# Scaled rows, gamma and the sum to X one tick later; VectorE's steps in another order

### What does this kernel compute?

```python
out = jnp.einsum('ne,end->nd', w_dense, y).reshape(B, S, D)      # two experts per batch
x = x + _layer_norm(out + _layernorm(x), gamma, beta)            # ends the first expert layer
h = _layernorm(x)
norm = jnp.power(jnp.sum(adj, axis=-1) + 1e-06, -0.5)[..., None]
f_hom = jnp.einsum('bnm,bmd->bnd', adj, (h @ theta) * norm) * norm
gate = jax.nn.sigmoid(h @ W_t + b_t)
x = x + jax.nn.elu(gate * f_hom + (1.0 - gate) * (h @ W_h))      # the second convolution
logits = _layernorm(x) @ router_w.T                              # starts the second expert layer
```

### What does the change do?

One lag is added: L_N (scaling by ScalarE, and GpSimd's sum of X and beta) is 2, and every lag behind it grows by one. ScalarE scales before gelu, not behind it. In VectorE's tick the addition of exp's result to X goes from the head to the middle, and steps of different batches alternate. GpSimd takes the third roots a tick later. yb has three buffers for the sum, and oo one.

```diff
--- before.py
+++ after.py
@@ -229,7 +229,7 @@
         ajflat = AJ[:].rearrange("p a t s -> p (a t s)")
         NM = 8
         mn = ajflat.rearrange("p (a t c) -> p a t c", a=NM, t=T)
-        dd, oo = xbeta[:, 2:4], yb[:, 2:4]
+        dd, oo = xbeta[:, 2:4], yb[:, 3]
         W2s = wflat.rearrange("p (e c d) -> p e c d", e=E, c=FC)
         SR = [n * E for n in NTB]
         b2half = [b2flat[:, start * D:end * D] for start, end in of_b]
@@ -331,7 +331,7 @@
         PS_LOGITS, PS_LOAD, PS_INDEX, PS_HOT, PS_B1, PS_DENSE = range(1, 7)
         IN_PROBS, IN_INDEX, IN_HOT, IN_WEIGHT, IN_DENSE, IN_DENSE_T, IN_DONE = range(1, 8)
 
-        L_Y, L_SUM, L_X2, L_ZT, L_PR, L_HOM, L_O = 1, 1, 2, 3, 4, 4, 5
+        L_Y, L_SUM, L_N, L_X2, L_ZT, L_PR, L_HOM, L_O = 1, 1, 2, 3, 4, 5, 5, 6
         GROUP = 4
         ALONE = (B - L_O) // GROUP * GROUP
         LAST_GELU = B - 1
@@ -342,8 +342,8 @@
             exp_at[first + GROUP - 1 + L_O + 1] = [(first, GROUP)]
             for m in range(first, first + GROUP):
                 x3_at[m + GROUP + L_O + 1] = [m]
-        exp_at[LAST_GELU + 1] = [(ALONE, GROUP)]
-        for m in range(ALONE + GROUP, B):
+        exp_at[LAST_GELU + 1] = [(ALONE, LAST_GELU + 2 - L_O - ALONE)]
+        for m in range(LAST_GELU + 2 - L_O, B):
             exp_at[m + L_O] = [(m, 1)]
         after = max(x3_at) + 1
         assert after > LAST_GELU + 1
@@ -392,7 +392,7 @@
 
         def stats_at(t):
 
-            return ([t - L_X2] if 0 <= t - L_X2 < B else []), x3_at.get(t, [])
+            return ([t - L_X2] if 0 <= t - L_X2 < B else []), x3_at.get(t - 1, [])
 
         def ranks_at(b):
 
@@ -678,7 +678,8 @@
                     normalise(t, t - L_X2)
                 if 0 <= t - L_SUM < B:
                     pow_of_sum(t - L_SUM)
-                    with_beta(t - L_SUM)
+                if 0 <= t - L_N < B:
+                    with_beta(t - L_N)
                 if t == ROUTED:
                     gp.wait_ge(d_pad[0], PADS[0] * 16)
                 for j in dispatched_at(t):
@@ -800,7 +801,7 @@
             def scaled(n):
                 act.wait_ge(f_pow, n + 1)
                 for t in range(T):
-                    last = act.activation(yb[:, n % 2, t], yb[:, n % 2, t], ACT.Copy, scale=q[:, n % 4, 0, t:t + 1])
+                    last = act.activation(yb[:, n % 3, t], yb[:, n % 3, t], ACT.Copy, scale=q[:, n % 4, 0, t:t + 1])
                 last.then_inc(f_n, 1)
 
             def gelu(n):
@@ -859,10 +860,10 @@
                     act.wait_ge(c_wcp, 1)
                     act.activation(Wc[:].rearrange("p a c -> p (a c)"), ps[7][:, 0:3 * D], ACT.Copy)
                     act.activation(cols[:, 2:2 + E], ps[7][:, 3 * D:3 * D + E], ACT.Copy).then_inc(c_wc, 1)
+                if 0 <= t - L_N < B:
+                    scaled(t - L_N)
                 if t < B:
                     gelu(t)
-                if 0 <= t - L_SUM < B:
-                    scaled(t - L_SUM)
                 if t < B:
                     norm_rows(t)
                 for first, count in exp_at.get(t, []):
@@ -1187,7 +1188,7 @@
                 block = 0 if ms[0] < FIRST else 1
                 at, n = (ms[0] - of_b[block][0]) * T, len(ms) * T
                 dve.wait_ge(c_lgp, lg_done(ms[0]))
-                dve.wait_ge(c_pow, stats_before[x3_tick[ms[0]] + 1])
+                dve.wait_ge(c_pow, stats_before[x3_tick[ms[0]] + 2])
                 dve.tensor_tensor(lgt[block][:, at:at + n], ps[7][:, 0:n * E].rearrange("p (t e) -> p t e", e=E),
                                   rstd[:, B + ms[0]:B + ms[0] + len(ms)].rearrange("p b t -> p (b t)").unsqueeze(2).to_broadcast([P, n, E]), ALU.mult).then_inc(c_lg, 1)
 
@@ -1195,16 +1196,12 @@
                 n, k, m = t - L_SUM, t - L_X2, t - L_O
                 summed, second, mixed = 0 <= n < B, 0 <= k < B, 0 <= m < B
                 third = x3_at.get(t, [])
-                slot, v, w, o = t % 4, n % 2, k % 2, m % 2
+                slot, v, w, o = t % 4, n % 3, k % 3, m % 2
                 py = ps[1].rearrange("p (k t c) -> p k t c", k=K, t=T)
                 if t - 2 in x3_at:
                     logits(x3_at[t - 2])
                 if t == ROUTING:
                     route_logits(0)
-                for j in third:
-                    dve.wait_ge(c_exp, exp_count[j])
-                    dve.wait_ge(c_t2, j + 1)
-                    dve.tensor_tensor(tokens(X, j), tokens(X, j), mn[:, j % NM], ALU.add).then_inc(x3_rdy, 1)
                 if second:
 
                     dve.wait_ge(f_n, k + 1)
@@ -1219,19 +1216,18 @@
                 if second:
                     dve.wait_ge(f_gm, k + 1)
                     dve.wait_ge(f_xbeta, k + 1)
-                    dve.tensor_tensor(tokens(X, k), yb[:, w], xbeta[:, w], ALU.add).then_inc(x2_rdy, 1)
-                for at, j in enumerate(third):
-                    held(x3_rdy, j + 1, 1 + at)
-                    for i in range(T):
-                        dve.bn_stats(stc[:, slot % 2, 1 + at, i], X[:, j * T + i]).then_inc(c_st3, 1)
+                    dve.tensor_tensor(tokens(X, k), yb[:, w], xbeta[:, k % 2], ALU.add).then_inc(x2_rdy, 1)
+                if mixed:
+
+                    dve.wait_ge(c_o, m * 3 + 1)
+                    dve.scalar_tensor_tensor(dd[:, o], th[:, m % 3], 1.0, dd[:, o], ALU.add, ALU.mult).then_inc(c_o, 1)
                 if second:
                     held(x2_rdy, k + 1, 5)
                     for i in range(T):
                         dve.bn_stats(stc[:, slot % 2, 0, i], X[:, k * T + i]).then_inc(c_st, 1)
-                for at, j in enumerate(third):
-                    held(c_st3, j * 2 * T + (1 - at) * T, 3 + at)
-                    for i in range(T):
-                        dve.bn_aggr(mvc[:, slot, 1 + at, i], stc[:, slot % 2, 1 + at, i]).then_inc(c_st3, 1)
+                if mixed:
+                    dve.wait_ge(c_o, m * 3 + 2)
+                    dve.scalar_tensor_tensor(oo, dd[:, o], 0.5, het[:, m % 4], ALU.mult, ALU.add).then_inc(c_o, 1)
                 if second:
                     held(c_st, k * 2 * T + T, 6)
                     for i in range(T):
@@ -1240,29 +1236,34 @@
                     dve.wait_ge(f_xb, n + 1)
                     dve.wait_ge(f_y, n + 1)
                     dve.scalar_tensor_tensor(yb[:, v], py[:, 0], wk[:, n, 0:1], xb[:, n % 4], ALU.mult, ALU.add).then_inc(f_sum, 1)
-                if mixed:
-
-                    dve.wait_ge(c_o, m * 3 + 1)
-                    dve.scalar_tensor_tensor(dd[:, o], th[:, m % 3], 1.0, dd[:, o], ALU.add, ALU.mult).then_inc(c_o, 1)
+                for j in third:
+                    dve.wait_ge(c_exp, exp_count[j])
+                    dve.wait_ge(c_t2, j + 1)
+                    dve.tensor_tensor(tokens(X, j), tokens(X, j), mn[:, j % NM], ALU.add).then_inc(x3_rdy, 1)
                 if summed:
                     dve.wait_ge(f_sum, n * 2 + 1)
                     dve.scalar_tensor_tensor(yb[:, v], py[:, 1], wk[:, n, 1:2], yb[:, v], ALU.mult, ALU.add).then_inc(f_sum, 1)
                 if mixed:
-                    dve.wait_ge(c_o, m * 3 + 2)
-                    dve.scalar_tensor_tensor(oo[:, o], dd[:, o], 0.5, het[:, m % 4], ALU.mult, ALU.add).then_inc(c_o, 1)
+                    dve.wait_ge(c_o, m * 3 + 3)
+                    dve.tensor_scalar(mn[:, m % NM], oo, 0.0, None, ALU.min).then_inc(c_mn, 1)
+                for at, j in enumerate(third):
+                    held(x3_rdy, j + 1, 1 + at)
+                    for i in range(T):
+                        dve.bn_stats(stc[:, slot % 2, 1 + at, i], X[:, j * T + i]).then_inc(c_st3, 1)
                 if summed:
                     held(f_sum, n * 2 + 2)
                     for i in range(T):
-                        dve.bn_stats(st[:, v, i], yb[:, v, i]).then_inc(f_st, 1)
-                if mixed:
-                    dve.wait_ge(c_o, m * 3 + 3)
-                    dve.tensor_scalar(mn[:, m % NM], oo[:, o], 0.0, None, ALU.min).then_inc(c_mn, 1)
+                        dve.bn_stats(st[:, n % 2, i], yb[:, v, i]).then_inc(f_st, 1)
+                for at, j in enumerate(third):
+                    held(c_st3, j * 2 * T + (1 - at) * T, 3 + at)
+                    for i in range(T):
+                        dve.bn_aggr(mvc[:, (slot + 1) % 4, 1 + at, i], stc[:, slot % 2, 1 + at, i]).then_inc(c_st3, 1)
                 if summed:
                     held(f_st, n * 2 * T + T)
                     for i in range(T):
-                        dve.bn_aggr(mv[:, n % 4, i], st[:, v, i]).then_inc(f_st, 1)
+                        dve.bn_aggr(mv[:, n % 4, i], st[:, n % 2, i]).then_inc(f_st, 1)
                 if mixed:
-                    dve.scalar_tensor_tensor(tokens(X, m), oo[:, o], 0.0, tokens(X, m), ALU.max, ALU.add).then_inc(c_t2, 1)
+                    dve.scalar_tensor_tensor(tokens(X, m), oo, 0.0, tokens(X, m), ALU.max, ALU.add).then_inc(c_t2, 1)
                 if t == ROUTING + 4:
                     route_ranks(0)
```

### What did one profiled run look like?

How to read it: one execution, slowest core, us unless ns; L and a number is a source line. 1 busy time by engine, 2 the same in 40 slices (tenths; PEclk the granted TensorE clock), 3 DMA queues, 4 the chain that set the end, 5 groups by cost and what they waited for, 6 DMA issues and landing times.

```text
span 857.4 us, 19811 instructions
## 1 busy us (share of the span) xinstructions
PE 713.4 (83%) x4334; PEld 577.1 (67%) x4335; DVE 511.7 (60%) x2543; ACT 456.1 (53%) x1167; POOL 557.1 (65%) x775
## 2 busy tenths in 40 slices
PE   4899988898878888887582699999999999999930
PEld 4788876676667666766451487787788887866620
DVE  4778942465756659885557555454545555555534
ACT  3566674665655656556441255555555555554420
POOL 6999963677566565687886677772444447777730
PEclk9999995999999999999796799999999999999975
DMA  6997534467765676551011244442222223333248
GB/s 166 304 287 238 174 133 124 146 166 153 160 135 113 167 140 157 135 123 48 22 42 51 71 115 113 111 115 69 57 57 57 59 57 86 93 91 89 81 139 281
DMA packets 118854, 105.56 MB, mean 123 GB/s; under 512 B 13565, under 2 KB 101371, under 8 KB 118793
## 3 DMA queue, kind: packets, MB, share of 16 engines
q1 hardware_dynamic: 107320, 84.88, 38.4%
q0 software_dynamic: 8480, 17.14, 6.4%
q10 hardware_dynamic: 2992, 2.88, 1.0%
HBM read 63.76 MB, written 41.61 MB: 123 GB/s over the span
## 4 chain that ended last, share of the span: by engine, by line
POOL 40%; PE 27%; issue 12%; DVE 11%; ACT 5%; DMA 4%; SPq 0%; POOLq 0%; ACTq 0%; DVEq 0%
POOL slots_dram L669 13%; PE PS L1580 7%; POOL z L662 6%; PE PS L1602 6%; PE PS L1603 6%; POOL rstd L655 4%; POOL q L593 3%; PE PS L1594 3%; POOL xx L606 3%; POOL q L641 3%; POOL rstd L611 2%; DVE rows_sb L1222 2%; DVE xbeta L1217 2%; DMA AT<-y_dram 1%; ACT yb L803 1%
## 5 line engine op out<-in xcount | busy, mean ns | idle before, releaser
L1305 DVE SCALAR_TENSOR_TENSOR xb<-PS,W2b 128x341 f32<-128x341 f32 x144 | 82.7, 574 | 145.0 <-ACT W2b L883 142.3
L694 POOL DMA_INDIRECT y_dram<-W2b,scatter_i x96 | 96.5, 1005 | 92.1 <-ACT W2b L893 78.0
L669 POOL DMA_INDIRECT slots_dram<-rows_sb,slot_i x128 | 125.3, 979 | 43.8 <-issue 37.4
L1580 PEld LDWEIGHTS PS<-w2T,yb 128*128 128x128 f32 (+1 forms) x864 | 113.0, 191 | 46.9 <-issue 39.6
L883 ACT ACTIVATE W2b<-PS,W2b 128x341 f32<-128x341 f32 x144 | 78.7, 546 | 108.6 <-PE PS L1603 108.2
L1580 PE MATMUL PS<-w2T,yb 128*128 (+1 forms) x864 | 124.7, 281 | 4.1 <-ACT yb L899 2.8
L1602 PE MATMUL PS<-w1T,W2b 128*128 x288 | 108.1, 457 | 0.0
L1603 PE MATMUL PS<-w3T,W2b 128*128 x288 | 107.5, 455 | 0.0
L893 ACT ACTIVATE W2b<-PS,gate 128x128 f32<-128x128 f32 x144 | 53.0, 368 | 66.7 <-PE PS L1580 38.4
L803 ACT ACTIVATE yb<-yb,q 128x128 f32<-128x128 f32 x64 | 22.2, 394 | 106.8 <-POOL q L641 106.8
L1603 PEld LDWEIGHTS PS<-w3T,W2b 128*128 128x128 f32 x288 | 55.3, 192 | 28.4 <-issue 1.1
(11 more groups left out here) (266 smaller groups left out, 1633.0 us busy)
## 6 DMA issues: line engine op xcount, KB each, us to landing
slots_dram<-pad_row SPq DMA_DIRECT2D x12, 798.0 KB, 8.3
W2b<-slots_dram SPq DMA_DIRECT2D x144, 66.5 KB
W1b<-in_L_ffn_W SPq DMA_DIRECT2D x72, 128.0 KB, 2.4
AJ<-in_adj SPq DMA_DIRECT2D x32, 256.0 KB, 4.2
adjT_dram<-AT SPq DMA_DIRECT2D x32, 256.0 KB, 3.9
W2b<-W_dram SPq DMA_DIRECT2D x64, 128.0 KB, 2.5
AT<-adjT_dram SPq DMA_DIRECT2D x32, 256.0 KB, 3.1
rows_sb<-in_x SPq DMA_DIRECT2D x32, 128.0 KB, 4.1
```

The lines of the kernel that those rows point to most:

```text
L669: gp.indirect_dma_start(slots_dram, bass.IndirectOffsetOnAxis(ap=slot_i[:, j, k:k + 1].bitcast(mybir.dt.uint32), axis=0), rows_sb[:, j], N ...
L694: gp.indirect_dma_start(y_dram, bass.IndirectOffsetOnAxis(ap=scatter_i[:, m:m + 1].bitcast(mybir.dt.uint32), axis=0), YS[:, v], None, boun ...
L1305: dve.scalar_tensor_tensor(hh[:, v % 2, 0:H], ps[3 + v % 2][:, 0:H], XS[:, v, D + 4:D + 5], sg[:, v % 2], ALU.mult, ALU.mult).then_inc(e_h ...
L1580: last = pe.matmul(ps[6 + v % 2][:, 0:D], hhT[0:h, v % 2, c], w2T[0:h, bass.ds(e_of_y, 1), c].rearrange("p o d -> p (o d)"), start=(c == 0 ...
```

### How fast was the old version?

| | |
|---|---|
| time, median of 3 runs | 861.8 us (860.28 to 862.93) |
| the profiled execution's own time | 859.17 us |
| its span | 857.4 us |
| busy: TensorE (PE) | 713.4 us, 83% |
| busy: GpSimd (POOL) | 557.1 us, 65% |
| busy: VectorE (DVE) | 511.7 us, 60% |
| busy: ScalarE (ACT) | 456.1 us, 53% |
| chain that ended last, share by engine | POOL 40%, PE 27%, issue 12%, DVE 11%, ACT 5%, DMA 4% |

### What was expected?

Before routing, a once-per-tick loop through GpSimd, ScalarE and VectorE was taken to bound the pass, with TensorE next. Gains of about 20 us less 9 for two more ticks left 11 us: 851 us, 840 to 860 in 8 cases of 10.

### Did it help?

The edit hardly moved the run time (+0.36%).

The changed kernel takes 865.4 us (median of 10 runs, 863.59 to 867.2) beside 862.9 us for the kernel before on the same chip (859.49 to 864.32): a ratio of 1.0036, with a 95% interval of 1.002 to 1.0051. It is a little slower.

What follows compares the result with a forecast made beforehand.

Steps and rivals of the forecast that it cites:

- Two more ticks as the only cost: Second pass: one added tick fills the pipeline, one lengthens its end, about 4.5 us each; 9 us set against the gains.
- 20 us of gains: Second pass: 16 us up to the first dispatch, 1 to 2 us in earlier ticks, about 2.5 us where dispatches run.
- The strongest way to the slower side: GpSimd sets the tick near 8.2 us; gain under 7 us, two ticks cost 11, ending at 866 us; slower overall: 0.08.
- The loop through GpSimd, ScalarE and VectorE: Second pass before routing: closes once per tick; opening it takes four ticks from 35.5 to 31.4 us, 1 us a tick.
- 1.8 us of exp that were estimated to reach TensorE: Four ticks with one exp: ScalarE's exp and table loads were to add 1.8 us to TensorE's 4 x 7.4 us.
- TensorE as the next limit: Second pass before routing: TensorE, busy 66.76 of 80 us, was to set the new tick at 7.4 us.
- The addition of exp's result behind other work: VectorE's tick: placed behind work that need not wait, the addition was to lose its idle time, 30.0 us in all.
- The routing steps cost what they did: Second pass, routing on VectorE: its time was to stay unchanged, with no gain counted.
- The ticks with dispatches: Second pass where dispatches run: GpSimd is full, so only the wait for exp can go, about 2.5 us.
- the tick of filling: Start of the second pass: one more tick to fill the pipeline, costing about 4.5 us by estimate.
- the tail: End of the second pass: one more GpSimd tick of 6.5 us, less some 2 us of work moved ahead; costs about 4.5.

### Why was the prediction wrong?

The main cause: the change made a pass slower that its lines do not name. Both passes read a lag of one name, the second assignment holds for both, and so the first pass's transposes of z moved from lag 3 to lag 4, behind the copy on ScalarE that reads them, and TensorE and ScalarE waited for each other once in nearly every tick. With that lag put back to 3 and all else of the change kept, the kernel took 841.6 us, 2.1% less than the 859.2 us of the kernel before beside it; with the lag alone set to 4 in the kernel before, it took 883.4 us. The first pass went from 3.3 to 4.0 us a tick, and the second pass began at 168.8 instead of 146.0 us. The second pass gained 17.5 us, the first lost 22.9, and the kernel as changed is 0.36% slower.

- **Two more ticks as the only cost** (851 us, by 20 us of gains less 9 us). This is the step that failed: the list of costs lacked the first pass. The diff showed the new value of the lag, and the code of the first pass shows a second use of its name; the sum followed only the second. The range of 840 to 860 us would have held the time without this, 841.6 us (beside 859.2 for the kernel before, a gain of 17.6 us where 11 were forecast).
- **The strongest way to the slower side** (GpSimd sets the new tick at about the old length, 866 us). The time, 865.4 us, came out near it by luck: the second pass was not slow, with 30.1 us for four ticks, and GpSimd, which with VectorE does set the new tick, sets it at 7.5 us and not at 8.2.
- **The loop through GpSimd, ScalarE and VectorE opens when scaling gets its own tick.** Right for the part through ScalarE: VectorE's wait for the scaled rows, 33.1 us in the kernel before, is gone. Apart from the place of the addition of exp's result, the edits to the second pass were not tried one by one, so what each of them gave is not shown. Four ticks with an exp were forecast at 31.4 us instead of 35.5, and took 30.1: four times 7.5, without the 1.8 us of exp that were estimated to reach TensorE. No run shows that term: the tick with the exp took no longer than the others. From z to z, 19 intervals before the routing ticks took 315.67 - 159.77 = 155.9 us before and 324.02 - 187.40 = 136.6 us after, 19.3 us less; the forecast for these ticks was 16 and 1 to 2 us.
- **TensorE as the next limit, at 7.4 us a tick.** The size was right, the engine only nearly. A shorter loop, without ScalarE, still closes once per tick: the chain of a tick after the change runs from GpSimd's root over z, the second root and the sum with beta to VectorE's sum to X and its statistics, and back to GpSimd, 7.5 us. TensorE, 91% busy from 260 to 340 us, waits a little for z in most ticks (9.3 us in 23 waits from 180 to 400 us). Two limits lie close together.
- **The addition of exp's result behind other work.** The 30.0 us of its idle time did vanish, but the new place was not what did it: with the addition back at the head of VectorE's tick (and the first pass at lag 3) it waited 0.8 us in all, and the kernel took 837.0 us, 4.6 less than with the addition in the middle. In the middle the addition runs beside GpSimd's root, which then takes 1.18 us instead of 1.03; eleven ticks are 2.2 us longer so, and the rest of the 4.6 us is open.
- **The routing steps cost what they did.** Wrong by 5.6 us, to the good: the six intervals of z through routing took 370.91 - 315.67 = 55.2 us before and 373.69 - 324.02 = 49.7 us after. Why was not tried.
- **The ticks with dispatches give 2.5 us, the tick of filling costs 4.5, the tail 4.5.** About right: the next six intervals of z took 53.2 us before and 50.2 after, 3.0 less; from the first product to the first z on the chain they were 13.8 and 18.6 us, 4.8 more; from the last z to the last third root 27.4 and 33.0 us, 5.6 more.

By the terms, the second pass gained 19.3 + 5.6 + 3.0 - 4.8 - 5.6 = 17.5 us, where 11 were forecast; the routing term is most of the difference.

### What carries over to other kernels?

Where one constant changes, look for every place that reads it, by when it is read and not by where it stands: functions that are called later see the last value that its name was given. In a kernel of engines with lags, what counts of a lag is its order against the lag of the step that reads the result: 2 and 3 gave the same time here, and 4, one past the reader's 3, cost 24 us. And when a pass shows a gain and the kernel does not, compare the times at which the passes begin before looking for a new wait in the one that was changed.

### What did the runs show of the hardware?

VectorE's sum of two operands in SBUF and a GpSimd instruction that runs beside it delay each other in these traces, and the later one pays. Two ticks of the kernel before show both orders (timeline; start us, us):

```profile
268.10 0.72 POOL L630 TENSOR_TENSOR xb<-xb,b2b 128x256 f32<-128x256 f32 x1 [0.88 <-ACT xb L797]
268.15 0.96 DVE L1222 TENSOR_TENSOR rows_sb<-yb,xbeta 128x256 f32<-128x256 f32 x1
```

```profile
277.10 0.41 DVE L1222 TENSOR_TENSOR rows_sb<-yb,xbeta 128x256 f32<-128x256 f32 x1
277.12 0.98 POOL L630 TENSOR_TENSOR xb<-xb,b2b 128x256 f32<-128x256 f32 x1 [1.03 <-ACT xb L797]
```

Where GpSimd starts first, it takes 0.72 us, and VectorE's sum 0.96 us; where VectorE starts 0.02 us earlier, its sum takes 0.41 us and GpSimd 0.98. With no GpSimd instruction beside it VectorE's sum takes 0.42 us (at 288.17 us in the same trace). After the change the sum to X starts some 0.14 us behind GpSimd's sum in 21 ticks in a row, from 184.52 to 327.79 us, and takes 0.86 or 0.87 us, on the chain in each of them; an order that parts the two was not tried. GpSimd's root pays likewise: it takes 1.18 us where VectorE's addition of exp's result starts 0.12 us ahead of it, and 1.03 us with that addition elsewhere in the tick. The Trainium skill, in "SBUF — State Buffer", section "Who interferes with whom", says that a VectorE instruction with two inputs in SBUF contends with a GpSimd instruction that reads SBUF, and that the order of issue decides which of them is blocked. The four rows above agree with it.
